# Graph network on one core: one long compare per digit in the degree histogram, and 24 early chunks instead of 28

**Profiler page.** One profiled execution on the slowest core, in us unless ns is written; L12 is line 12 of the kernel. 1 busy time (PEld: TensorE's weight loads), 2 busy tenths in 40 slices (PEclk: granted clock), 3 DMA queues, 4 the chain that ended last, 5 costly groups with the idle time before them and its releaser, 6 DMA issues.

```text
span 6112.3 us, 74496 instructions
## 1 busy us (share of the span) xinstructions
PE 3778.3 (62%) x19562; PEld 2501.6 (41%) x19563; DVE 2892.6 (47%) x6134; ACT 738.2 (12%) x2424; POOL 3087.1 (51%) x3210
## 2 busy tenths in 40 slices
PE   0054333335655656566567777878777787787778
PEld 0054222332322323233245555555455555555555
DVE  2088323324433433333345555555555554565555
ACT  0000000000000000000122222212222221222222
POOL 7702555554445445555445555555554554555553
PEclk9999555557777777777777878878777877888787
DMA  2001111110001001011001111111110111111110
GB/s 41 16 0 30 27 27 26 30 27 15 15 15 15 15 15 15 15 16 16 16 18 20 20 19 21 19 19 22 19 21 18 20 20 19 20 22 20 21 21 13
DMA packets 238296, 119.48 MB, mean 20 GB/s; under 512 B 148880, under 2 KB 226065, under 8 KB 238161
## 3 DMA queue, kind: packets, MB, share of 16 engines
q0 software_dynamic: 102528, 52.70, 6.0%
q1 hardware_dynamic: 124969, 48.99, 3.6%
q10 hardware_dynamic: 10768, 17.44, 0.8%
HBM read 113.94 MB, written 4.92 MB: 19 GB/s over the span
## 4 chain that ended last, share of the span: by engine, by line
PE 33%; another core or an unknown queue 30%; issue 16%; DVE 13%; DVEq 5%; ACT 2%; ACTq 0%
PE ps L729 12%; PE ps L610 8%; PE ps L717 6%; PE ps L644 3%; DVE acc_b L858 3%; DVE prod_a L962 2%; DVEq L926 2%; DVE prod_a L971 2%; DVEq L925 1%; PE ps L632 1%; PE ps L676 1%; PE ps L763 1%; PE ps L765 1%; ACT hid L546 1%
## 5 line engine op out<-in xcount | busy, mean ns | idle before, releaser
L431 POOL DMA_INDIRECT g<-table,idx x2980 | 2862.8, 961 | 2893.3 <-issue 896.3
L729 PE MATMUL ps<-w_s,hid 128*128 128x256 f32 x3328 | 1077.5, 477 | 376.7 <-ACT hid L546 320.8
L729 PEld LDWEIGHTS ps<-w_s,hid 128*128 128x128 f32 x3328 | 747.2, 236 | 925.0 <-issue 403.9
L921 DVE TENSOR_TENSOR acc_a<-acc_a,ps 33x68 f32 (+1 forms) x416 | 91.4, 220 | 1791.5 <-remote 1583.3
L644 PE MATMUL ps<-split_s,prod_a 128*128 128x512 bf16 x1736 | 643.7, 456 | 168.4 <-DVE prod_a L962 100.6
L1152 DVE TENSOR_TENSOR prod_b<-ps,q 128x768 f32<-128x768 f32 x416 | 395.9, 952 | 367.0 <-remote 279.1
L546 ACT ACTIVATE hid<-ps,b_s 64x512 f32<-64x512 f32 x416 | 283.1, 681 | 2344.4 <-remote 1325.1
L717 PE MATMUL ps<-ef,w_s 32*64 32x512 f32 x832 | 527.8, 714 | 45.8 <-issue 40.4
L1167 DVE TENSOR_REDUCE msg_b<-prod_b 128x128 f32<-128x1024 f32 x416 | 502.7, 1208 | 0.0
L610 PE MATMUL ps<-onehot,g 128*33 128x68 f32 x2880 | 281.5, 270 | 311.1 <-issue 166.1
L610 PEld LDWEIGHTS ps<-onehot,prod_a 128*128 128x128 f32 x3328 | 447.0, 209 | 38.2 <-issue 21.2
(11 more groups left out here) (127 smaller groups left out, 2755.5 us busy)
## 6 DMA issues: line engine op xcount, KB each, us to landing
g<-table,idx POOLq DMA_INDIRECT x2980
ef<-edge_t SPq DMA_DIRECT2D x208, 128.0 KB
ef<-src_rows ACTq DMA_DIRECT2D x27, 512.0 KB
prod_b<-src_rows SPq DMA_DIRECT2D x124, 64.0 KB
idx<-src_chunks SPq DMA_DIRECT2D x416, 4.0 KB
g<-x_rows,idx POOLq DMA_INDIRECT x224
sh<-sh_chunks SPq DMA_DIRECT2D x208, 16.0 KB
table<-hn ACTq DMA_DIRECT2D x5, 320.0 KB, 3.5
```

Source lines behind the costliest of these rows:

```text
L431: pool.indirect_dma_start(out=g[:, j, t, 0:FEAT], out_offset=None, in_=table, in_offset=bass.IndirectOffsetOnAxis(ap=idx[:, j, t:t + 1], a ...
L729: mm = pe.matmul(w_ps[h][:, t, :], hid[:, h, P * t:P * t + P], w2_s[:, :], start=True, stop=True)
```

**Starting point.**

| quantity | value |
|---|---|
| time, median of 3 | 6123.77 us (6113.86 to 6128.46) |
| profiled execution | 6114.14 us, span 6112.3 us, clock 0.763 |
| busy over the span | PE 3778.3, PEld 2501.6, DVE 2892.6, ACT 738.2, POOL 3087.1 us |
| gathers of early rows (POOL), 224 | 3.3 us to about 295 us |
| histogram (DVE and PE) | 36 us to about 554 us |
| first gather from the scaled table | 566.5 us |
| loop with early chunks, last sum added | 1399 us |
| loop of chunks alone | about 1423 us to 3060 us |

**Computes.**

```python
h = relu(layernorm(x))
deg_out = segment_sum(ones, src)            # how often each node is a source: the histogram
deg_in  = segment_sum(ones, dst)
h1   = h * rsqrt(max(deg_out, 1))           # table1 in the kernel
agg  = segment_sum(h1[src], dst) * rsqrt(max(deg_in, 1))
x    = x + relu(agg @ weight + bias)
...
x    = x + second_layer(relu(layernorm(x)), src, dst, edge_attr_4, edge_attr_32)   # per-edge MLP and tensor product
```

**Patch.** Each batch of the histogram issues one compare per digit over all four groups of four tiles, in place of four; the output, the order of its elements and the arithmetic are as before. The constant `EARLY` goes from 28 to 24, and with it all that is worked out from it: early gathers 192 instead of 224, the loop with early chunks 12 iterations (24 early and 48 other chunks) instead of 14 (28 and 56), the loop alone 34 iterations of four chunks (136) instead of 31 (124).

```diff
-EARLY = 28
+EARLY = 24
...
                     for iota, dig, oh, m in ((iota_p, dig_p, oh_p, P), (iota_r, dig_r, oh_r, NR)):
-                        for k in range(QUADS):
-                            ins = dve.tensor_tensor(
-                                oh[:, b, k, :, :], iota,
-                                dig[:, None, bass.ds(n * HB + k * QUAD, QUAD)].to_broadcast([P, m, QUAD]),
-                                ALU.is_equal)
+                        ins = dve.tensor_tensor(
+                            oh[:, b, :, :, :], iota[:, None, :, :].to_broadcast([P, QUADS, m, QUAD]),
+                            dig[:, bass.ds(n * HB, HB)].rearrange("p (q t) -> p q t", t=QUAD)[:, :, None, :].to_broadcast(
+                                [P, QUADS, m, QUAD]),
+                            ALU.is_equal)
                     ins.then_inc(hist_ready, 1)
```

**After the run.** Faster: a run takes 3.6% less time than it did.

The changed kernel takes 5911.62 us (median of 10 runs, 5861.64 to 5923.7), the kernel before, timed again beside it, 6132.7 us (10 runs): a ratio of 0.9635, 95% interval 0.9606 to 0.9663. That is 221 us less, where 48 us less was forecast. The profiled execution of the changed kernel took 5933.5 us (span 5931.6 us).

A forecast was written before the change was run, and what follows sets the result against it. The prediction took the histogram, held until after the early gathers and then paced by DVE, and the layer 1 loops as the path: -42 - 37 - 5 + 36 = -48 us, so 6076 us, range 6035 to 6105.

The forecast's parts named there:

- Where the kernel is bound, in the stage of the histogram: Histogram: hardly moves until 322.54 us, 27 us after the last gather; then DVE sets the pace, 2.46 us a batch.
- The 43 us that it gave as the pace until then: Histogram beside early gathers: a batch of compares comes only once in some 43 us, up to about 320 us.
- a few more are done early: 5 us: Histogram during gathers: if instructions hold batches back, fewer per batch let a few more finish early, saving 5 us.
- the 37 us that the prediction gave to shorter batches: Histogram after the gathers: longer compares shorten each batch by some 0.4 us, over some 93 batches 37 us.
- The length of a batch: Histogram: six fixed shares of 0.08 us less bring a batch from 2.46 to 2.05 us, above PE's 1.66.
- The way to a slower kernel that the prediction named: Histogram compares lose 0.52 ns an element: 3.9 us a batch, some 140 us more, near 6260 us; slower had chance 0.12.
- Fewer early chunks: Early gathers: a chunk costs 10.5 us, so four fewer let the histogram go free 42 us sooner.
- What the loops give back: Layer 1 loops: 12 chunks move from 9.6 us beside early work to 12.9 us alone; 36 us taken as lost.

**Why the prediction was wrong.**

The main cause of the measured outcome is that the long compares let the histogram run during the early gathers. Before, it stood still until they were over: from 78 us on a batch came once in 43 to 46 us, and 94 of the 104 batches ran between 322 us and 554 us, when no gather did. With the long compare alone (28 early chunks kept) 102 batches ran between 40 and 250 us, beside the gathers, and layer 1 began at 396.5 us in place of 588.9 us, 192 us sooner; the kernel took 0.9676 of the time before (0.9624 to 0.9728). With 24 early chunks alone it took 0.996 (0.9935 to 0.9985).

- **Where the kernel is bound, in the stage of the histogram: right, and not used.** The prediction read that the histogram hardly moves until 27 us after the last gather, and that DVE sets its pace from there; both are so. (The 43 us that it gave as the pace until then stand in none of the rows that it named; DVE's waits from 122 us on were of 40.8 to 43.1 us.) It took the standstill as given, and asked only when it ends.
- **The step that failed: the end of the standstill, put in the sum as "a few more are done early: 5 us".** What holds batches back was thought to go by instructions, if anything, and to be eased a little by fewer of them. In its place the runs showed that the standstill went altogether: with the long compare alone layer 1 began 192 us sooner. Less the 37 us that the prediction gave to shorter batches, that is about 155 us (an estimate) where the sum has 5. It doesn't go by instructions: with twelve register steps added to each batch the histogram still ran through (layer 1 began at 358.6 us, 357.4 us without them), and with the 16 short compares of before and a pause of POOL after each gather it ran through too. It goes with the gathers. In the four runs with gathers at 0.95 to 0.96 us on average during the histogram, PE's count reached DVE tens of microseconds late; in the four in which DVE's compares made gathers wait (1.72 us each beside long compares, once 252 us beside short ones), no compare had to wait for it. Quick gathers alone do not tell which way this works, since a DVE that stands still slows nothing. But the same short compares ran freely from 322.54 us, 27 us after the last gather, and while one gather was held for 252 us: the count is late only with gathers running, or for some 25 us after them.
- **The length of a batch: right.** 2.05 us was forecast from the rows, 2.04 us was measured (from 1,600 to 2,048 elements a compare grows from 977 to 1211 ns, 0.52 ns an element as forecast). The way to a slower kernel that the prediction named, that the longer pattern loses this rate, did not come about. But the saving of 37 us was worked out over batches after the gathers, and there are none left.
- **Fewer early chunks: right in size, in part by luck.** 42 us were forecast, because the histogram would go free that much sooner. With short compares it was so: it went free at 277.26 in place of 322.54 us, and layer 1 began 42.8 us sooner (546.1 in place of 588.9 us). In the changed kernel the histogram no longer waits for the gathers. There the 39.1 us (layer 1 from 357.4 in place of 396.5 us) came another way: the stage now ends with the early gathers themselves, and there are 32 fewer of them.
- **What the loops give back: open.** 36 us were forecast. Single profiled executions show 129.2 - 111.9 = 17 us between the kernels before and after, 34 us between 28 and 24 chunks with short compares, and 7 us less, not more, between 28 and 24 chunks with long ones (2511.0 in place of 2518.3 us for both loops).
- **The sum.** -42 - 37 - 5 + 36 = -48 us, against -221 us by the medians and -181 us by the two profiled executions (-231.5 us up to layer 1, +17 us in its loops, +33.5 us in layer 2, which the change doesn't touch).

What was argued and not shown: by which path gathers hold back PE's count, and what decides whether a gather has to wait for DVE's compares. That late counts and gathers go together is shown by eight traces, and by runs that put gathers and compares together differently. The recorded times of the semaphores show the same elsewhere. In the loop of chunks alone of the kernel before (1440 to 3030 us), take the counts after the matmuls of line 610. Where no gather had run for 4 us, all 54 stand within 0.02 us of the matmuls' end; of the 68 others, 60 stand more than 1 us after it (median of the 68: 11.4 us). In the kernel after (1080 to 2850 us) it is 58 of 58, and 66 of 78 (11.6 us). So the delay is still in the changed kernel, in a shorter form: between 1200 and 2600 us DVE's line 921 waits 501.7 us in 55 waits named "remote", PE's work included. What it would be worth to be rid of the delay was not measured.

**What to carry to other kernels.**

An idle time put down to "remote" or "issue" before an instruction that waits for an engine which, by its records, was done long ago is a cost of its own: ask what else ran during it, and whether the change alters that, before taking it as given. A stage that two engines share can go one of two ways, with one engine or the other held up. Here three compares of four elements ahead of each long one were enough to turn one into the other; then the sum of removed overheads says little. When such a standstill goes, look for the next wait at once: here the stage is now bound by the early gathers, and DVE waits 44.85 us for a square root that stands behind them in ACT's queue.

**What the runs showed of the hardware.**

- **Beside gathers at full pace, PE's count reaches DVE late.** PE's 16 matmuls take 1.67 us by the records, and their count came up to 86 us after their recorded end (DVE waited up to 43.1 us at a time), against 0.02 us at most in the kernel after; when gathers end, the first free batch still comes 27 us later (295 to 322.5 us). In the loop of chunks alone of the kernel before, the count after the matmuls of line 610 came 0.02 us at most after their end where no gather had run for 4 us, and 11.4 us after it in the median of the others. By what path is not known. That it is no loading of code is seen from the instruction queues: from 100 to 322 us of the kernel before, in which five batches came, the table of DMA queues (queue, kind: packets, MB, share) lists none of their packets:

```profile
q0 software_dynamic: 4945, 2.54, 7.6%
q1 hardware_dynamic: 3024, 0.61, 1.2%
```

  The Trainium skill, "Runtime: NRT & Kernel Launch", section "Instruction fetch mechanics", states that a taken branch to code outside the buffered blocks forces a fetch; the trace has no such fetch here.
- **DVE's compares hold up POOL's gathers, but not always.** A gather took 0.94 us alone, 1.73 us beside unbroken compares of 1.2 and 1.0 us, and once 252.28 us beside unbroken compares of 512 and 400 elements (a batch of eight every 2.45 us), where a POOL instruction stood between gathers. Yet at the start of the kernel before (38 to 43 us) five gathers of 0.94 to 0.95 us ran beside such compares, and neither was delayed. The Trainium skill, "SBUF — State Buffer", section "Who interferes with whom", states that a DVE instruction with two SBUF inputs contends with a GpSimd instruction that reads SBUF, and infers that `tensor_tensor` does not hold up the making of DMA descriptors. The first half agrees with the 1.73 us and the 252.28 us, and not with the five undelayed gathers. These compares are `tensor_tensor`, so the inference does not fit the two long times, unless what was held up was the gather's reading of its indices; no run separates that from the making of descriptors.
- **It does not take much to tip the balance.** Three compares of 4 elements ahead of each long one, 0.3 us or so, moved layer 1's start from 357.4 to 541.5 us; twelve register steps moved it by 1.2 us.
